# Scores turned by fp32 products with the identity in 64x64 tiles, output projection by rows in 64x64 tiles, and q, k, v ahead of the values

## The chip, the cores and the metric

The kernel runs on all 8 cores of one Trainium2 chip. The metric is device time in microseconds (us) of the slowest core; lower is better. The cores don't exchange data: each takes half of one of four images, and repeats the statistics of the whole image for itself.

## The reference, cut to what matters

The input is x of shape (4, 512, 512, 64), fp32. Two layers are added to it:

```python
x = x + window_attention(group_norm(x))   # windows of 8x8 pixels, 4 heads of 16
x = x + spectral_conv(group_norm(x))      # rfft2, 32x17 modes mixed, irfft2

# window_attention, x is (windows, 64 tokens, 64 channels)
x = x + modulator[None]
q, k, v = split(einsum('bnc,dc->bnd', x, w_qkv) + b_qkv)
attn = softmax(einsum('bhnd,bhmd->bhnm', q * scale, k))
out = einsum('bhnm,bhmd->bhnd', attn, v)
out = einsum('bnc,dc->bnd', out, w_proj) + b_proj
```

The second normalisation needs sums over the whole result of the first layer.

## The kernel before

There are four passes. Pass 1 reads all of x for the first statistics. Pass 2 does the attention, adds its result to x (x1), and takes the transform along the width of x1 down to a few modes. Pass 3 finishes the modes, pass 4 transforms back and writes the output. The change touches pass 2 alone (`pass2`, from L262), which is most of the time.

Pass 2 goes over 64 strips of 8 image rows. A strip has 64 windows and is done in 8 ticks of 8 windows each; an item is the work of one tick, 4 pairs of windows by 2. The program is unrolled and written by hand: every engine has its own `tick(s, c)` with strip s and tick c, and an engine does what stands in it in that order. Engines meet through semaphores alone: `wait_item(eng, sem, s, off, per, n)` waits for n items of strip s+off. The work of one item is spread over ticks: q, k, v in tick c, scores two ticks later, turning three, values four. The steps are:

- TensorE `project` (L414 q and k, L422 v) writes `qkv_banks`, two banks of PSUM, of which columns 0 to 383 of each are used. q and k go in 64x64 tiles with 128 columns, v in 64x64 tiles with 32 columns.
- ScalarE `spread` moves k to `k_sb` (L573) and v to `v_diag` (L580). VectorE `move_q` moves q to `q_sb` (L649), and waits for v_diag first. GpSimd `mask_k` makes `k_heads` (L714).
- TensorE `scores` (L438), 32x64 tiles. VectorE `less_maximum` takes the row maximum (L622) and subtracts it (L626), which gives `shifted`.
- TensorE `turn` (L454) transposes `shifted` in 8 pieces of 128x128, in transpose mode, into two banks. ScalarE `exponentials` (L550) takes one bank each, into `probs`.
- TensorE `values` (L471 values, L480 sums of the exponentials), 128x32 tiles. ScalarE `inverse_sums` takes ln (L561) and exp of its negative (L564). VectorE `normalise` (L640) writes `heads`.
- When a strip's heads are complete, TensorE `project_out` (L510) multiplies them by `w_out`, a matrix of 128x128 with two equal 64x64 blocks and zeros elsewhere, 4 products a tick for 4 ticks. VectorE `residual` (L663) adds x in 128x512 pieces.
- GpSimd `fold` makes sums and differences of the two halves of x1, TensorE `width_transform` (L496) uses them, ScalarE moves the result (L592). The output projection, the width transform and the last sums share one bank, `out_bank`.
- ScalarE squares x1 (L600), GpSimd adds the squares (L748) and the modulator (L737). SyncE issues all transfers.

TensorE's order in a tick is scores, values, width transform (ticks 2 and 4), q k v, turning, output projection (ticks 5, 6, 7 and 0). An fp32 product leaves two records in the trace, each with a weight load; a transpose leaves one.

Of the kernel before, what the change touches and what calls it, by code (L numbers as in the profile page):

```python
# [256 lines left out]
def pass2(nc, ext, x1, y1, stats1, sqsum, ones, S):  # L257
# [4 lines left out]
    UP = 2  # L262
    UN = CH // UP
    NU = NC * UN
# [9 lines left out]
    with ExitStack() as c:  # L274
# [7 lines left out]
        v_diag = sb("v_diag", [P, 4, CH * 2, 2, 2, HD])  # L282
# [3 lines left out]
        probs = sb("probs", [P, 2, CH, 2, 2, N])  # L286
# [21 lines left out]
        value_bank, out_bank = bank("value_bank"), bank("out_bank")  # L308
# [26 lines left out]
        def ended(c):  # L335

            return (-2, c - 5) if c >= 5 else (-3, c + 3)
# [10 lines left out]
        def _(sp):  # L348
# [16 lines left out]
            def body(s):  # L365
# [4 lines left out]
                if live(s, -3) and s - 3 < S // 2:  # L370

                    wait_item(sp, x1_ok, s, -3, NG, NG)
                    slot = (s - 3) % RING
                    sp.dma_start(x1[s - 3], xs[:, slot].rearrange("p r i a c -> p (r i a c)")).then_inc(stored[slot], 16)
# [26 lines left out]
        def _(pe):  # L401
# [42 lines left out]
            def turn(s, t):  # L444
                if not live(s, -1, t):
                    return

                wait_item(pe, shift_ok, s, -1, NC, t + 1)
                for u in range(UN):
                    wait_item(pe, probs_ok, s, -1, NU, UN * t + u - 1)  # L450
                    for j in range(UP):
                        for g in range(2):
                            o = (2 * j + g) * P
                            last = nc.tensor.transpose(turn_bank[u][:, o:o + P],  # L454
                                                       shifted[:, t % 2, g, UP * u + j].rearrange("p h n -> p (h n)"),
                                                       ident[:])
                    last.then_inc(turn_ps, 1)

            def values(s, t):
                if not live(s, -1, t):  # L460
                    return

                wait_item(pe, probs_ok, s, -1, NU, UN * t + UN)
                wait_item(pe, vd_ok, s, -1, NC, t + 1)
                wait_item(pe, heads_ok, s, -1, NC, t)

                for pair in range(CH):
                    for ab in range(2):
                        for g in range(2):
                            o = 64 * ab + 32 * g  # L470
                            nc.tensor.matmul(value_bank[o:o + 32, pair * N:pair * N + N],  # L471
                                             v_diag[:, t % 4, 2 * pair + g, ab].rearrange("p h k -> p (h k)"),
                                             probs[:, t % 2, pair, g, ab ^ (pair % 2), :], start=True, stop=True)
                for ab in range(2):
                    for g in range(2):
                        o = 64 * ab + 32 * g
                        first = probs[:, t % 2, 0, g, ab, :]
                        ends = 2 * P + (1 - 2 * ab) * N
                        every = bass.AP(first.tensor, first.offset, [list(first.ap[0]), [4 * P, 2], [ends, 2], [1, N]])
                        last = nc.tensor.matmul(value_bank[o:o + 32, CH * N:2 * CH * N],  # L480
                                                ones_diag[:].rearrange("p h k -> p (h k)"), every, start=True, stop=True)
                last.then_inc(value_ps, 1)

            def width_transform(s, half):
# [4 lines left out]
                wait_item(pe, x1_ok, s, -3, NG, NG)  # L489
                wait_item(pe, y_ok, s, -3, 2, half)  # L490
                for a in range(2):
                    for eo in range(2):
                        for r in range(2):
                            o = 32 * (2 * eo + r)
                            rows = slice(4 * half + 2 * r, 4 * half + 2 * r + 2)
                            last = nc.tensor.matmul(out_bank[o:o + 32, 0:2 * C], fwd_w[:, eo, a, :], folded[:, eo, rows, a, :],  # L496
# [3 lines left out]
            def project_out(s, c):  # L500
                off, g = ended(c)
                if g >= NG or not live(s, off):
# [3 lines left out]
                wait_item(pe, x1_ok, s, off, NG, g)  # L506
                wait_item(pe, y_ok, s, off - 1, 2, 2)
                for i in range(GRP):
                    tok = heads[:, (s + off) % 2, GRP * g + i].rearrange("p w j -> p (w j)")
                    last = nc.tensor.matmul(out_bank[:, i * P:(i + 1) * P], tok, w_out[:], start=True, stop=True)  # L510
                last.then_inc(out_ps, 1)

            def tick(s, c):
                scores(s, c - 2)
                values(s, c - 4)
                if c in (2, 4):
                    width_transform(s, c // 2 - 1)
                project(s, c)
                turn(s, c - 3)
                project_out(s, c)  # L520
# [13 lines left out]
            for k in range(GRP):  # L534
                last = nc.tensor.matmul(out_bank[:, 0:1], sum_sq[:, k * P:(k + 1) * P], ones[:],
# [5 lines left out]
        def _(act):  # L541
            def exponentials(s, t):
                if not live(s, -1, t):
                    return

                for u in range(UN):
                    unit = UN * t + u
                    wait_item(act, turn_ps, s, -1, NU, unit + 1)
                    wait_item(act, value_ps, s, -1, NC, t - 1)
                    nc.scalar.activation(probs[:, t % 2, UP * u:UP * u + UP].rearrange("p a g h n -> p (a g h n)"), turn_bank[u][:], ACT.Exp)\  # L550
# [15 lines left out]
            def spread(s, t):  # L566
# [5 lines left out]
                part = lambda lo, hi: qkv_banks[:].rearrange("p (b n) -> p b n", b=2)[:, :, lo:hi]  # L572
                nc.scalar.activation(k_sb[:, t % 2].rearrange("p o w n -> p o (w n)"), part(P, 2 * P), ACT.Identity,  # L573
                                     bias=b_in[:, 1:2]).then_inc(k_ok, 1)
                wait_item(act, value_ps, s, -1, NC, t - 3)
                for h in range(2):
                    rows = slice(64 * h, 64 * h + 64)
                    src = part(2 * P, 3 * P)[rows].rearrange("p b (m k) -> p b m k", k=HD)
                    dst = v_diag[rows, t % 4, :, :, h, :].rearrange("p m a k -> p a m k")
                    last = nc.scalar.activation(dst, src if h == 0 else src[:, ::-1], ACT.Copy)  # L580
                last.then_inc(vd_ok, 1)

            def tick(s, c):
                inverse_sums(s, c - 4)
                if c in (2, 4) and live(s, -3):
                    half = c // 2 - 1

                    wait_item(act, y_ps, s, -3, 2, half + 1)
                    slot = (s - 3) % 2
                    if half == 0 and s >= 5:  # L590
                        act.wait_ge(y_stored[slot], (s - 3) // 2 * 64)
                    nc.scalar.activation(width_modes[:, slot, half], out_bank[:, 0:2 * C], ACT.Copy).then_inc(y_ok, 1)  # L592
                spread(s, c)
                exponentials(s, c - 3)
                if 1 <= c < 5 and live(s, -3):
                    q = c - 1

                    wait_item(act, x1_ok, s, -3, NG, NG)
                    wait_item(act, sum_ok, s, -3, NG, q - 1)
                    nc.scalar.activation(sq[:, q % 2, :], xs[:, (s - 3) % RING, 2 * q:2 * q + 2].rearrange("p r i a c -> p (r i a c)"),  # L600
                                         ACT.Square).then_inc(sq_ok, 1)
# [13 lines left out]
        def _(dve):  # L615
            def less_maximum(s, t):
# [8 lines left out]
                wait_item(dve, turn_ps, s, -1, NU, UN * (t - 1))  # L625
# [4 lines left out]
            def normalise(s, t):  # L630
# [4 lines left out]
                if t == 0:  # L635
                    wait_item(dve, out_ps, s, -3, NG, NG)
# [7 lines left out]
            def move_q(s, t):  # L644
                if not live(s, -1, t):
# [4 lines left out]
                                        qkv_banks[:].rearrange("p (b n) -> p b n", b=2)[:, :, 0:P], b_q[:], None,  # L650
                                        ALU.add).then_inc(q_ok, 1)

            def residual(s, c):
                off, g = ended(c)
                if g >= NG or not live(s, off):
                    return

                wait_item(dve, out_ps, s, off, NG, g + 1)
                slot = (s + off) % RING
                if g == 0:  # L660
                    dve.wait_ge(loaded[slot], ((s + off) // RING + 1) * 16)
                row = xs[:, slot, 2 * g:2 * g + 2].rearrange("p r i a c -> p (r i a c)")
                nc.vector.tensor_tensor(row, out_bank[:], row, ALU.add).then_inc(x1_ok, 1)  # L663

            def tick(s, c):
                move_q(s, c - 1)
                normalise(s, c - 5)
# [4 lines left out]
                less_maximum(s, c - 2)  # L672

# [28 lines left out]
            nc.vector.tensor_copy(sqsum[:], out_bank[:, 0:1]).then_inc(sums_out, 1)  # L702
# [3 lines left out]
        def _(pool):  # L706
# [12 lines left out]
            def fold(s, off, g):  # L719
# [3 lines left out]
                wait_item(pool, x1_ok, s, off, NG, g + 1)  # L723
# [6 lines left out]

            def tick(s, c):
                if c % 2 == 0 and live(s, 0):
                    g, slot = c // 2, s % XT

                    pool.wait_ge(xt_loaded[slot], (s // XT + 1) * 16)
                    part = xt[:, slot, WG * g:WG * (g + 1)]
                    nc.gpsimd.tensor_tensor(part, part, mod_cur[:].unsqueeze(1).to_broadcast([P, WG, N]), ALU.add)\  # L737
                        .then_inc(xt_sum, 1)
                if c >= 6:
                    fold(s, -2, c - 6)  # L740
                elif c < 2:
                    fold(s, -3, c + 2)
                elif live(s, -3):
                    q = c - 2

                    wait_item(pool, sq_ok, s, -3, NG, q + 1)
                    wait_item(pool, sum_ok, s, -3, NG, q)
                    nc.gpsimd.tensor_tensor(sum_sq[:], sum_sq[:], sq[:, q % 2, :], ALU.add).then_inc(sum_ok, 1)  # L748
# [414 lines left out]
```

## Time and profile before

| | us |
|---|---|
| median of 3 runs (lowest, highest) | 3274.54 (3208.72, 3302.44) |
| the profiled execution | 3231.63 |
| its span on the slowest core, 7 | 3229.8 |
| spans of the 8 cores | 3198.3 to 3229.8 |

| engine of core 7 | busy us | share |
|---|---|---|
| TensorE matmul | 2940.3 | 91% |
| VectorE | 2171.5 | 67% |
| ScalarE | 1861.7 | 58% |
| GpSimd | 1477.0 | 46% |

Shares are means over four passes with different limits. Pass 2 lies between about 210 and 2850 us, so its own rows have to be read. Busy time of TensorE is modelled at its end, so the distance between the starts of two groups says more than their busy time. A group that starts late shows in brackets how long it was idle and what ended that. The records count as "issue" what waited for nothing that the profile shows.

### The profile page before, as it was taken

Reading aid. Unit: us, or ns where it says so; the run is one execution under the profiler, and the core shown is the slowest. Engines: PE = TensorE matmul, PEld = TensorE weight load, DVE = VectorE, ACT = ScalarE, POOL = GpSimd, SP = SyncE. Lnnn points to the kernel's source line nnn. Section 1 sums busy time; section 2 is a strip of 40 time slices with the busy share of each in tenths; the row PEclk is TensorE's granted clock in tenths of the full one; section 3 lists DMA queues with packets and bytes.
Section 4 is the critical chain, followed back from the end, with each engine's and each line's share of the span. In section 5 each row is a group of like instructions: output and inputs, shape, how many; then the busy total and the mean of one; then the engine's idle time right before and its main releaser. Section 6 shows DMA issues by size and latency. Waiting matters only on the chain. (4 is left out here: it accounts for less than half of the span.)

```text
span 3229.8 us, 160669 instructions; the slowest of 8 cores (3198.3 to 3229.8 us)
## 1 busy us (share of the span) xinstructions
PE 2940.3 (91%) x71806; PEld 2231.2 (69%) x71806; DVE 2171.5 (67%) x2664; ACT 1861.7 (58%) x4083; POOL 1477.0 (46%) x2052
## 2 busy tenths in 40 slices
PE   8868999999999999999999999999999999943889
PEld 1127777777787777777777777777888788722443
DVE  8966777776777777777767777777667766612454
ACT  5645666666666666666666666666656656601120
POOL 0003555555655555555555555555555555410000
PEclk9989999999999999999999999999889988966665
DMA  9972222222222222222211111111111111073778
GB/s 313 335 234 76 87 91 86 84 83 84 84 84 84 84 83 84 84 83 84 71 58 57 60 56 65 62 58 58 54 47 57 57 57 44 5 202 125 263 254 283
DMA packets 80300, 340.71 MB, mean 105 GB/s; under 512 B 28540, under 2 KB 38332, under 8 KB 42752
## 3 DMA queue, kind: packets, MB, share of 16 engines
q1 hardware_dynamic: 79616, 330.43, 30.2%
q8 instruction: 571, 9.36, 1.1%
q14 instruction: 113, 0.93, 0.1%
HBM read 258.55 MB, written 71.57 MB: 102 GB/s over the span
## 5 line engine op out<-in xcount | busy, mean ns | idle before, releaser
L714 POOL TENSOR_SCALAR k_heads<-k_sb,head_mask 128x256 f32<-128x256 f32 x1024 | 476.9, 478 | 807.8 <-ACT k_sb L573 807.7
L622 DVE TENSOR_REDUCE peak<-score_banks 128x16 f32<-128x1024 f32 x512 | 626.9, 1224 | 143.4 <-PE score_banks L438 126.2
L626 DVE TENSOR_TENSOR shifted<-score_banks,peak 128x1024 f32<-128x1024 f32 x512 | 626.8, 1224 | 17.6
L649 DVE TENSOR_SCALAR q_sb<-qkv_banks,b_q 128x256 f32<-128x256 f32 x512 | 247.8, 484 | 580.1 <-ACT v_diag L580 580.1
L438 PE MATMUL score_banks<-k_heads,q_sb 32*64 32x128 f32 x16384 | 580.8, 278 | 5.2 <-issue 4.2
L561 ACT ACTIVATE log_sum<-value_bank 128x256 f32<-128x256 f32 x512 | 196.6, 384 | 669.0 <-PE value_bank L480 669.0
L454 PE MATMUL turn_bank<-ident,shifted 128*128 128x128 f32 x4096 | 572.5, 284 | 8.5 <-issue 4.6
L550 ACT ACTIVATE probs<-turn_bank 128x512 f32<-128x512 f32 x1024 | 556.1, 594 | 16.4 <-PE turn_bank L454 4.0
L438 PEld LDWEIGHTS score_banks<-k_heads,q_sb 32*64 32x64 f32 x16384 | 453.1, 134 | 82.6 <-issue 51.5
L454 PEld LDWEIGHTS turn_bank<-ident,shifted 128*128 128x128 f32 x4096 | 447.7, 143 | 32.6 <-issue 8.2
L728 POOL TENSOR_TENSOR folded<-xs 128x256 f32<-128x256 f32 x512 | 362.8, 730 | 159.6 <-DVE xs L663 159.6
L737 POOL TENSOR_TENSOR xt<-xt,mod_cur 128x512 f32<-128x512 f32 x256 | 326.9, 1277 | 236.7 <-DMA xt<-in_x_t 236.7
L471 PE MATMUL value_bank<-probs,v_diag 128*32 128x64 f32 x16384 | 341.8, 224 | 70.8 <-ACT probs L550 66.2
L748 POOL TENSOR_TENSOR sum_sq<-sum_sq,sq 128x512 f32<-128x512 f32 x256 | 326.5, 1275 | 161.2 <-ACT sq L600 160.6
L580 ACT ACTIVATE v_diag<-qkv_banks 64x256 f32<-64x256 f32 x1024 | 380.6, 372 | 6.1
L471 PEld LDWEIGHTS value_bank<-probs,v_diag 128*32 128x32 f32 x16384 | 257.0, 111 | 176.5 <-ACT probs L550 126.4
L414 PE MATMUL qkv_banks<-xt,w_qk 64*64 64x128 f32 x8192 | 351.1, 287 | 21.6 <-POOL xt L737 18.3
L414 PEld LDWEIGHTS qkv_banks<-xt,w_qk 64*64 64x64 f32 x8192 | 223.8, 135 | 210.9 <-issue 209.1
L573 ACT ACTIVATE k_sb<-qkv_banks,b_in 128x256 f32<-128x256 f32 x512 | 243.0, 475 | 194.4 <-PE qkv_banks L422 194.4
L422 PE MATMUL qkv_banks<-w_v,xt 64*64 64x32 f32 x16384 | 328.3, 217 | 19.2 <-issue 19.2
L422 PEld LDWEIGHTS qkv_banks<-w_v,xt 64*64 64x64 f32 x16384 | 324.9, 137 | 20.5 <-issue 20.5
L480 PE MATMUL value_bank<-probs,ones_diag 128*32 128x256 f32 x4096 | 323.3, 386 | 1.0 <-issue 1.0
(122 smaller groups left out, 2757.1 us busy)
## 6 DMA issues: line engine op xcount, KB each, us to landing
p_x<-in_x SPq DMA_DIRECT2D x64, 1024.0 KB, 7.7
xt<-in_x_t SPq DMA_DIRECT2D x64, 1024.0 KB, 5.0
xs<-in_x SPq DMA_DIRECT2D x64, 1024.0 KB, 5.3
x<-xs SPq DMA_DIRECT2D x32, 1024.0 KB, 4.6
p_x<-x SPq DMA_DIRECT2D x32, 1024.0 KB, 9.7
out<-p_x SPq DMA_DIRECT2D x32, 1024.0 KB, 8.8
wt<-in_w_mix SPq DMA_DIRECT2D x8, 2176.0 KB, 30.1
y<-width_modes SPq DMA_DIRECT2D x128, 18.0 KB
```

The lines of the kernel that those rows point to most:

```text
L414: nc.tensor.matmul(qkv_banks[to:to + 64, o:o + P], w_qk[rows, i, 64 * ab:64 * ab + 64], tok[rows, odd::2, :], start=True, stop=True)
L422: last = nc.tensor.matmul(qkv_banks[to:to + 64, o:o + 2 * HD], tok[rows, pair, :], w_v[rows, h].rearrange("p g k -> p (g k)"), start=True, ...
L438: last = nc.tensor.matmul(score_banks[64 * half:64 * half + 64, o:o + P], q_sb[rows, t % 4, pair % 2, pair // 2, :], k_heads[rows, t % 4, ...
L454: last = nc.tensor.transpose(turn_bank[u][:, o:o + P], shifted[:, t % 2, g, UP * u + j].rearrange("p h n -> p (h n)"), ident[:])
L471: nc.tensor.matmul(value_bank[o:o + 32, pair * N:pair * N + N], v_diag[:, t % 4, 2 * pair + g, ab].rearrange("p h k -> p (h k)"), probs[:, ...
L550: nc.scalar.activation(probs[:, t % 2, UP * u:UP * u + UP].rearrange("p a g h n -> p (a g h n)"), turn_bank[u][:], ACT.Exp)\
L580: last = nc.scalar.activation(dst, src if h == 0 else src[:, ::-1], ACT.Copy)
L622: nc.vector.tensor_reduce(peak[:, t % 2, :], rows, axis=AX.X, op=ALU.max).then_inc(peak_ok, 1)
L626: nc.vector.tensor_tensor(shifted[:, t % 2].rearrange("p g w h n -> p (g w h) n"), rows, peak[:, t % 2, :].unsqueeze(2).to_broadcast([P, C ...
L714: last = nc.gpsimd.tensor_scalar(k_heads[:, c % 4, :, :, h, :].rearrange("p o w n -> p (o w) n"), k_sb[:, c % 2].rearrange("p o w n -> p ( ...
L728: last = nc.gpsimd.tensor_tensor(folded[:, eo, rows].rearrange("p r i c -> p (r i) c"), side(0), side(1), op)
L737: nc.gpsimd.tensor_tensor(part, part, mod_cur[:].unsqueeze(1).to_broadcast([P, WG, N]), ALU.add)\
```

## The change

- **Turning** (`turn`): each transpose of 128x128 becomes 4 fp32 products of 64x64 with the identity, which makes 32 products an item in place of 8 transposes. The two banks of `turn_bank` now hold the two halves of the rows, `probs` is laid out to match, and both exponentials follow one wait.
- **Output projection** (`project_out`): one image row of the strip a tick in all 8 ticks, in place of two rows a tick in 4 ticks. A product of 128x128 becomes 4 of 64x64 less the zero blocks, thus 8 products a tick with 64 columns, into the columns 384 to 511 of `qkv_banks` that were free. It waits for q of the item before to be moved. `residual` adds 128x256 pieces in every tick.
- **Order**: on TensorE scores, output projection, q k v, values, width transform (ticks 1 and 5), turning. On ScalarE squares (even ticks), k and v, inverse sums, width modes, exponentials. On VectorE residual, maximum and subtract, q, normalise. On GpSimd modulator and fold in even ticks, squares added in odd ones, k_heads in all.
- `v_diag` has 8 buffers in place of 4; for the second half of a strip the two 64-partition halves of values are swapped, so that the rows of `w_out` fit. The width transform has a bank of its own, `y_bank`.

```diff
             def turn(s, t):
...
                 wait_item(pe, shift_ok, s, -1, NC, t + 1)
-                for u in range(UN):
-                    wait_item(pe, probs_ok, s, -1, NU, UN * t + u - 1)
-                    for j in range(UP):
-                        for g in range(2):
-                            o = (2 * j + g) * P
-                            last = nc.tensor.transpose(turn_bank[u][:, o:o + P],
-                                                       shifted[:, t % 2, g, UP * u + j].rearrange("p h n -> p (h n)"),
-                                                       ident[:])
-                    last.then_inc(turn_ps, 1)
+                wait_item(pe, probs_ok, s, -1, 2 * NC, 2 * t)
+                for pair in range(CH):
+                    for g in range(2):
+                        for h in range(2):
+                            for half in range(2):
+                                rows, to, o = slice(64 * half, 64 * half + 64), slice(64 * h, 64 * h + 64), N * (2 * pair + g)
+                                last = nc.tensor.matmul(turn_bank[half][to, o:o + N], shifted[rows, t % 2, g, pair, h, :],
+                                                        ident[rows, rows], start=True, stop=True)
+                last.then_inc(turn_ps, 1)
...
             def project_out(s, c):
-                off, g = ended(c)
-                if g >= NG or not live(s, off):
+                off, r = ended(c)
+                if not live(s, off):
                     return
 
                 wait_item(pe, heads_ok, s, off, NC, NC)
-                wait_item(pe, x1_ok, s, off, NG, g)
-                wait_item(pe, y_ok, s, off - 1, 2, 2)
-                for i in range(GRP):
-                    tok = heads[:, (s + off) % 2, GRP * g + i].rearrange("p w j -> p (w j)")
-                    last = nc.tensor.matmul(out_bank[:, i * P:(i + 1) * P], tok, w_out[:], start=True, stop=True)
+                wait_item(pe, x1_ok, s, off, PS, r)
+                if live(s, -1, c - 1):
+                    wait_item(pe, q_ok, s, -1, NC, c)
+                for i in range(2):
+                    tok = heads[:, (s + off) % 2, 2 * r + i].rearrange("p w j -> p (w j)")
+                    for side in range(2):
+                        for half in range(2):
+                            rows, to = slice(64 * half, 64 * half + 64), slice(64 * side, 64 * side + 64)
+                            o = 512 * (half ^ side) + 3 * P + C * i
+                            last = nc.tensor.matmul(qkv_banks[to, o:o + C], tok[rows, to], w_out[rows, rows],
+                                                    start=True, stop=True)
                 last.then_inc(out_ps, 1)
 
             def tick(s, c):
                 scores(s, c - 2)
+                project_out(s, c)
+                project(s, c)
                 values(s, c - 4)
-                if c in (2, 4):
-                    width_transform(s, c // 2 - 1)
-                project(s, c)
+                if c in (1, 5):
+                    width_transform(s, c // 4)
                 turn(s, c - 3)
-                project_out(s, c)
...
             def tick(s, c):
+                if c % 2 == 0:
+                    square(s, c)
+                spread(s, c)
                 inverse_sums(s, c - 4)
...
-                spread(s, c)
+                if c in (1, 5):
+                    move_modes(s, c // 4)
                 exponentials(s, c - 3)
...
             def tick(s, c):
-                move_q(s, c - 1)
-                normalise(s, c - 5)
                 if c == 0:
                     residual(s - 1, NC - 1)
                 else:
                     residual(s, c - 1)
                 less_maximum(s, c - 2)
+                move_q(s, c)
+                normalise(s, c - 4)
```

TensorE's instructions in the middle of pass 2 in the kernel before, two ticks of which the second has an output projection; equal neighbours are counted, in program products and not records:

```order
L438 MATMUL score_banks<-k_heads,q_sb 64x128 x16
L471 MATMUL value_bank<-probs,v_diag 32x64 x16
L480 MATMUL value_bank<-probs,ones_diag 32x256 x4
L414 MATMUL qkv_banks<-xt,w_qk 64x128 x8
L422 MATMUL qkv_banks<-w_v,xt 64x32 x16
L454 MATMUL turn_bank<-ident,shifted 128x128 x8
L510 MATMUL out_bank<-w_out,heads 128x128 x4
L438 MATMUL score_banks<-k_heads,q_sb 64x128 x16
```

The same place in the changed kernel, whose lines are its own:

```order
L445 MATMUL score_banks<-k_heads,q_sb 64x128 x16
L522 MATMUL qkv_banks<-w_out,heads 64x64 x8
L421 MATMUL qkv_banks<-xt,w_qk 64x128 x8
L429 MATMUL qkv_banks<-w_v,xt 64x32 x16
L479 MATMUL value_bank<-probs,v_diag 32x64 x16
L488 MATMUL value_bank<-probs,ones_diag 32x256 x4
L462 MATMUL turn_bank<-ident,shifted 64x64 x32
L445 MATMUL score_banks<-k_heads,q_sb 64x128 x16
```

The output projection moved from behind turning to ahead of q and k, q, k, v moved ahead of values, and turning has 32 instructions in place of 8.

VectorE in the kernel before, one tick with an output projection:

```order
L649 TENSOR_SCALAR q_sb<-qkv_banks,b_q 128x256
L640 TENSOR_TENSOR heads<-value_bank,inv_sum 128x4x16x4
L663 TENSOR_TENSOR xs<-out_bank,xs 128x512
L622 TENSOR_REDUCE peak<-score_banks 128x16
L626 TENSOR_TENSOR shifted<-score_banks,peak 128x1024
```

And in the changed kernel, one tick as all are:

```order
L683 TENSOR_TENSOR xs<-qkv_banks,xs 128x2x2x64
L642 TENSOR_REDUCE peak<-score_banks 128x16
L646 TENSOR_TENSOR shifted<-score_banks,peak 128x1024
L669 TENSOR_SCALAR q_sb<-qkv_banks,b_q 128x256
L660 TENSOR_TENSOR heads<-value_bank,inv_sum 128x4x16x4
```

The residual stands first, behind the normalise of the tick before, and q is moved in its own tick.

## Rows read from the trace of the kernel before

**Rows 1.** The page, part 1: busy us, share and records of each engine

```profile
PE 2940.3 (91%) x71806; PEld 2231.2 (69%) x71806; DVE 2171.5 (67%) x2664; ACT 1861.7 (58%) x4083; POOL 1477.0 (46%) x2052
```

**Rows 2.** Busy time by stretch: stretch, its length, engines, then granted clock, DMA

```profile
core 7: us, PE busy (x) PEld busy (x) DVE busy (x) ACT busy (x) POOL busy (x), PEclk, DMA share, GB/s
330.00:2280.00 1950.00, 1858.69 (x53304) 1540.47 (x53296) 1397.83 (x1765) 1295.06 (x3038) 1129.81 (x1568) 1.00 0.22 75
2283.00:2413.00 130.00, 129.42 (x3241) 107.45 (x3234) 86.08 (x107) 78.07 (x185) 68.45 (x94) 0.82 0.16 54
```

**Rows 3.** Timeline of TensorE: start us, busy us, group, count, idle before

```profile
1604.61 1.10 PE L438 MATMUL score_banks<-k_heads,q_sb 32*64 32x128 f32 x32
1606.01 0.65 PE L471 MATMUL value_bank<-probs,v_diag 128*32 128x64 f32 x32 [0.30 <-ACT probs L550]
1606.48 0.61 PE L480 MATMUL value_bank<-probs,ones_diag 128*32 128x256 f32 x8
1607.03 0.67 PE L414 MATMUL qkv_banks<-xt,w_qk 64*64 64x128 f32 x16
1607.52 0.62 PE L422 MATMUL qkv_banks<-w_v,xt 64*64 64x32 f32 x32
1608.07 1.09 PE L454 MATMUL turn_bank<-ident,shifted 128*128 128x128 f32 x8
1609.09 1.10 PE L438 MATMUL score_banks<-k_heads,q_sb 32*64 32x128 f32 x32
...
1610.96 0.61 PE L480 MATMUL value_bank<-probs,ones_diag 128*32 128x256 f32 x8
1611.39 0.62 PE L496 MATMUL out_bank<-folded,fwd_w 128*32 128x128 f32 x16
1611.94 0.67 PE L414 MATMUL qkv_banks<-xt,w_qk 64*64 64x128 f32 x16
...
1614.00 1.10 PE L438 MATMUL score_banks<-k_heads,q_sb 32*64 32x128 f32 x32
...
1622.46 1.09 PE L454 MATMUL turn_bank<-ident,shifted 128*128 128x128 f32 x8
1623.39 1.06 PE L510 MATMUL out_bank<-w_out,heads 128*128 128x128 f32 x8
1624.37 1.10 PE L438 MATMUL score_banks<-k_heads,q_sb 32*64 32x128 f32 x32
1625.41 0.65 PE L471 MATMUL value_bank<-probs,v_diag 128*32 128x64 f32 x32
```

**Rows 4.** Timeline of all engines, ScalarE and VectorE of the same ticks

```profile
1607.17 0.38 ACT L561 ACTIVATE log_sum<-value_bank 128x256 f32<-128x256 f32 x1 [0.69 <-PE value_bank L480]
1607.58 0.42 ACT L564 ACTIVATE inv_sum<-log_sum 128x256 f32<-128x256 f32 x1
1608.20 0.47 ACT L573 ACTIVATE k_sb<-qkv_banks,b_in 128x256 f32<-128x256 f32 x1 [0.20 <-PE qkv_banks L422]
1609.35 1.09 ACT L550 ACTIVATE probs<-turn_bank 128x512 f32<-128x512 f32 x2
1609.36 0.48 DVE L649 TENSOR_SCALAR q_sb<-qkv_banks,b_q 128x256 f32<-128x256 f32 x1 [1.10 <-ACT v_diag L580]
1609.76 0.41 DVE L640 TENSOR_TENSOR heads<-value_bank,inv_sum 128x256 f32<-128x256 f32 x1
1610.26 1.22 DVE L622 TENSOR_REDUCE peak<-score_banks 128x16 f32<-128x1024 f32 x1
1611.52 1.22 DVE L626 TENSOR_TENSOR shifted<-score_banks,peak 128x1024 f32<-128x1024 f32 x1
```

**Rows 5.** Waits of TensorE, 330 to 2280 us: total us, times, longest

```profile
PE qkv_banks L422 <- issue: 16.6, 16, 2.5
```

**Rows 6.** Timeline of TensorE where the granted clock is lower

```profile
2329.48 1.27 PE L454 MATMUL turn_bank<-ident,shifted 128*128 128x128 f32 x8
2330.69 1.29 PE L438 MATMUL score_banks<-k_heads,q_sb 32*64 32x128 f32 x32
```

More of the change, by code:

```diff
@@ L581, in spread, with square @@
                 last.then_inc(vd_ok, 1)
+            def square(s, c):
+                off, g = folding(c)
+                if not live(s, off):
+                    return
+                wait_item(act, x1_ok, s, off, PS, 2 * g + 2)
+                wait_item(act, sum_ok, s, off, NG, g - 1)
+                nc.scalar.activation(sq[:, g % 2, :], xs[:, (s + off) % RING, 2 * g:2 * g + 2].rearrange("p r i a c -> p (r i a c)"),
+                                     ACT.Square).then_inc(sq_ok, 1)
@@ L583, in tick, with move_modes @@
+            def move_modes(s, half):
+                if not live(s, -3):
+                    return
+                wait_item(act, y_ps, s, -3, 2, half + 1)
+                slot = (s - 3) % 2
+                if half == 0 and s >= 5:
+                    act.wait_ge(y_stored[slot], (s - 3) // 2 * 64)
+                nc.scalar.activation(width_modes[:, slot, half], y_bank[:, 0:2 * C], ACT.Copy).then_inc(y_ok, 1)
             def tick(s, c):
+                if c % 2 == 0:
+                    square(s, c)
+                spread(s, c)
@@ L729, in fold, with add_square, add_modulator @@
                 last.then_inc(fold_ok, 1)
-            def tick(s, c):
[L732 to L748, printed above, removed]
+            def add_square(s, c):
+                off, g = folding(c - 1)
+                if not live(s, off):
+                    return
+                wait_item(pool, sq_ok, s, off, NG, g + 1)
+                wait_item(pool, sum_ok, s, off, NG, g)
+                nc.gpsimd.tensor_tensor(sum_sq[:], sum_sq[:], sq[:, g % 2, :], ALU.add).then_inc(sum_ok, 1)
+            def add_modulator(s, c):
+                if not live(s, 0):
+                    return
+                g, slot = c // 2, s % XT
+                pool.wait_ge(xt_loaded[slot], (s // XT + 1) * 16)
+                part = xt[:, slot, WG * g:WG * (g + 1)]
+                nc.gpsimd.tensor_tensor(part, part, mod_cur[:].unsqueeze(1).to_broadcast([P, WG, N]), ALU.add)\
+                    .then_inc(xt_sum, 1)
+            def tick(s, c):
+                if c % 2 == 0:
+                    add_modulator(s, c)
+                    fold(s, c)
+                else:
+                    add_square(s, c)
                 mask_k(s, c)
```

96 lines of the change are left out of this document (42 added, 54 removed).

## The prediction, made before the changed kernel ran

> **What bounds the kernel now.** I read the page first, then busy time by stretch, then the timeline of TensorE alone, then that of the engines it waits for. TensorE is busy for 2940.3 us, 91% of the span [rows 1]. The stretch from 330 to 2280 us, all of it pass 2, has TensorE busy for 1858.69 of 1950 us at a granted clock of 1.00, while VectorE has 1397.83 and ScalarE 1295.06 [rows 2]. The reader is to see that TensorE has little air and the two others have a quarter or more.
>
> The timeline shows where the air is. Ticks come in three kinds [rows 3]. A plain one runs from scores at 1604.61 to scores at 1609.09: 4.48 us. In it the step from scores to values is 1.40, of which 0.30 is a wait for the exponentials. A tick with the width transform takes 4.91 (1609.09 to 1614.00). In a tick with the output projection, turning takes 0.93 (1622.46 to 1623.39), the projection 0.98 (to 1624.37), and scores 1.04 (to 1625.41) with no wait behind them; with values 0.47 and 0.54, q and k 0.49 and v 0.55 that is 5.00. A strip has 2 plain, 2 width and 4 projection ticks: 8.96 + 9.82 + 20.00 = 38.8 us.
>
> The plain tick waits because of a ring between two engines [rows 3, 4]: v ends (turning starts 1608.07), k_sb starts at 1608.20, and the exponentials, behind it and v_diag, at 1609.35; they end at 1610.44, values can start some 0.05 later, and the next q, k, v stand behind values. The turned scores lie ready; ScalarE comes to them late because k and v stand ahead.
>
> From 330 to 2280 us there are 53304 matmul records [rows 2]. A strip has 1088: per tick 32 scores, 16 + 32 for q, k, v, 32 + 8 values, 8 turning, and per strip 32 each for width and output. So 49.0 strips in 1950 us are 39.8 each, 1.0 above the clean strip. Part of that 1.0 are waits laid to "issue", 16.6 us of them ahead of the v projection alone [rows 5].
>
> **The change, part by part.** Let a tick be T and start with the scores.
>
> *Turning.* 8 records of 128x128 go, 64 records of 64x64 with 64 columns come (32 fp32 products, two records each). This operation is not in the trace. Its neighbours [rows 3]: values with 64 columns and 128x32 tiles, 32 records in 0.47, 14.7 ns each with no change of tile shape behind them; v projection in the same 64x64 tiles with 32 columns, 32 in 0.55, 17.2 ns, and a change behind. What a change of shape costs is read from turning itself: 0.93 before another 128x128 group, 1.02 before scores, so 0.09; less that, the v projection is at 14.4. Upper neighbour: q, k in 64x64 tiles with 128 columns, 16 in 0.49, 30.6 ns. Lower bound 13.4: at the end of width the change costs 0.12 (its 16 records of 128 columns take 0.55, while the 8 of 256 columns ahead of it, the same work with no change behind, take 0.43), and 0.55 - 0.12 = 0.43 for 32. The new record has the weights of the v projection and the columns of values, and both stand at 14; I take 14: 64 x 14 = 0.90, + 0.12 for the change = 1.02. Turning costs what it did. The bounds are 13.4 and 30.6.
>
> *Output projection.* Per strip 32 records of 128x128 (4 x 0.98 = 3.9 us) go; 16 of 64x64 per tick come, 16 x 14 = 0.22. It stands directly ahead of q, k, v in the same tile shape and adds no change of shape.
>
> *Order.* q, k, v now stand ahead of values. ScalarE gets k and v of this tick while values and turning run, and the exponentials are needed only behind the next tick's scores, output and q, k, v: 1.04 + 0.22 + 1.04 = 2.30 us of cover from the end of turning, against 0.13 + 1.09 = 1.22 needed. The wait of 0.30 goes; were the cover gone it would be up to 0.30 on 4 ticks of 8 again.
>
> TensorE's tick: scores 1.04, output 0.22, q and k 0.49, v 0.55, values 0.47 and 0.54, turning 1.02 = 4.33. Width twice a strip adds 0.43 + 0.55 - 0.54 = 0.44. Strip: 8 x 4.33 + 0.88 = 35.5, against 38.8: 3.3 us less.
>
> *What is late next.* Output projection of row r+1 waits for the residual of row r, and on VectorE the residual stands behind maximum, subtract, q and normalise, where normalise waits for ScalarE's inverse, which stands behind k and v. From the start of the output projection: 0.22 + 1.04 to the end of v, 0.13 to k_sb, 1.15 until ScalarE is past v_diag (1608.20 to 1609.35), 0.41 from ln to exp and 0.42 for it, 0.03 over, 0.41 normalise, 0.41 residual (a 128x256 operation like normalise), 0.05 back = 4.27 [rows 4]. VectorE alone: from scores' start 1.17 to the maximum, then 1.26 + 1.22 + 0.40 (q) + 0.40 + 0.41 = 4.86, less 1.17 is 3.69 of work. Both are under 4.33, the first by 0.06 only. Queued behind a late residual are the next maximum (free at 1.17 of the next tick) and the fold on GpSimd.
>
> *Small edits.* v_diag gets 8 buffers, the squares and the adds of squares spread over even and odd ticks, stores of x1 go out half a strip later, and y gets its own bank: ScalarE's sum is 1.15 + 0.83 + 1.09 + 0.32 (half a square) = 3.4 of 4.33, so these are hidden; without that slack a square would cost 0.63 on each even tick. The strip's next load of xs has three strips of ring ahead of it.
>
> *Instructions.* Records per tick go from 136 to 204 (turning +56, output +12 on average). If the 1.0 us per strip that the clean strip doesn't hold follows the count, it becomes 1.5: 0.5 back.
>
> **Sum.** 3.3 - 0.5 = 2.8 us for each of 64 strips = 179. Against the profiled execution's own 3231.63 us that is 3053. I add 0.03 a tick (15 us) for the tie with the second ring: 3068. The median of the runs shown, 3274.54, is 43 above the profiled one and the three runs span 94 us, so 3085 is taken, not quite half of the way.
>
> **Rivals.**
> *A, records dearer than the neighbours (slower).* The new record is the first with both 64 weights and 64 columns, and an array that can't hide the one behind the other, or turns row groups poorly, pays per record. Place: turning and output, 80 records a tick. The gain of 2.8 us a strip is spent at 2.8 / 640 = 4.4 ns, so at 18.4 ns; at a middle between 14 and 30.6, 22 ns, the tick is 4.97 and the time 3068 + 0.64 x 512 = 3396. Against it: q, k at 30.6 have twice the columns, and two neighbours with half of its load each start every 14 ns. Chance 0.12; at its lower end (18 ns) it is "no change".
> The Trainium skill, TensorE: Matmul & The Clock Gate, section "Wait — 56ns, not 53.3ns?", says that start-to-start never drops below about 25 ns however few the columns. This case's trace differs: 14.7 ns over 32 records of values [rows 3]. By that page's floor the 80 records would cost 80 x 11 = 880 ns a tick more, and the time would be 3068 + 450, about 3520.
> *B, the granted clock (slower).* In 2283 to 2413 us the clock is 0.82, and 3241 records in 130 us are 24.9 per us against 27.3 at 1.00 [rows 2]; turning takes 1.21 there (2329.48 to 2330.69) against 1.02, 1.18 times [rows 6]. The new tick has no wait that hides it, so a whole strip would be 35.5 x 1.18 = 41.9, 6.4 more. Should the denser stream and 64 real products in place of a pass-through hold it there in 2.8 / 6.4 = 44% of pass 2, the gain is gone; throughout, it is 3068 + 64 x 6.4 = 3478. Against it: the turned operand meets an identity, mostly zeros, and the output projection has half the products. Chance 0.06.
> The Trainium skill, same page, section "Seeing it yourself", tells of a current limiter at 13/16 of the clock once three cores of a die run dense matmuls, depending on the data. This case's trace agrees in the level, 0.82 [rows 2].
> *C, the second ring binds (smaller gain).* Four hand-overs of 0.08 more each make it 4.6: (4.6 - 4.36) x 512 = 123 on top of 3068, about 3190. For it: the margin is 0.06. Chance 0.15.
> *D, fetch (smaller gain).* If stalls grow three times, 1.0 to 3.0 a strip, 96 us more than summed: 3165. For it: waits of "issue" ahead of the group of 32 short records [rows 5]. Chance 0.10.
> Forecast, 3085: 0.57.
>
> **How the numbers follow.** The forecast alone spans 3020 (13.4 ns, no more stalls) to 3130. C and D reach 3200, A begins near 3230. So 2990 to 3230 leaves about 0.18 out, nearly all above. Faster by over 2%, about what a measurement of this kernel can tell, means under 3209: forecast 0.57, most of C and D 0.18, a little of A = 0.76. Within 2%: 0.12. Slower: 0.12, A's upper part and B.
>
> **What would show it.** Right: TensorE's plain tick near 4.35 with no wait ahead of values; turning's step 1.0 for 64 records; output 0.22; TensorE about 106,600 records (71806 + 28672 + 6144); VectorE idle only for scores and inverse, briefly. Wrong: turning's step at 1.4 or more (A); clock under 0.95 in the middle of pass 2 (B); output projection waiting for xs of the residual (C); "issue" waits in total over 150 us (D). Strips over 38 us would make the prediction wrong.

## The result and the profile after

The changed kernel takes 4005.28 us in the median of 4 runs (3994.82 to 4011.3) against 3241.63 us of the kernel before in its 4 runs (3208.55 to 3302.44). The ratio is 1.248, 95% interval 1.243 to 1.253: it is 25% slower. Two of those four runs of the kernel before (3274.54 and 3302.44), and some runs below, fell into a slower state of the chip: ratios and the times of the experiments are taken from the runs outside it. The profiled execution spans 4009.5 us, where 3229.8 stood before.

The page of the changed kernel, lines of its parts 1, 2, 3 and 5; the first row answers to [rows 1]:

```profile
PE 3157.8 (79%) x106622; PEld 2372.9 (59%) x106622; DVE 2223.9 (55%) x2920; ACT 1864.2 (46%) x4083; POOL 1471.6 (37%) x2052
...
PEclk9988899999998799999997999999999999996665
...
q8 instruction: 844, 13.83, 1.5%
...
L642 DVE TENSOR_REDUCE peak<-score_banks 128x16 f32<-128x1024 f32 x512 | 627.1, 1225 | 822.6 <-PE score_banks L445 822.6
L462 PE MATMUL turn_bank<-ident,shifted 64*64 64x64 f32 x32768 | 697.7, 230 | 236.6 <-issue 235.2
...
L445 PE MATMUL score_banks<-k_heads,q_sb 32*64 32x128 f32 x16384 | 640.5, 286 | 107.5 <-issue 105.4
```

The records are the 106,600 that were forecast. But no engine is full: TensorE fell from 91% to 79%, VectorE waits 822.6 us for scores, and TensorE itself waits for "issue", for no semaphore; such a wait is called a stall from here on. On this page these waits ahead of the seven TensorE groups of pass 2 (turning 235.2, scores 105.4, values 102.1, v 102.3, sums 31.2, q and k 39.0, output 43.3) come to 658.5 us.

The timeline of TensorE of the changed kernel answers to [rows 3]:

```profile
1600.58 0.46 PE L522 MATMUL qkv_banks<-w_out,heads 64*64 64x64 f32 x16
1600.86 0.62 PE L421 MATMUL qkv_banks<-xt,w_qk 64*64 64x128 f32 x16
1601.30 0.62 PE L429 MATMUL qkv_banks<-w_v,xt 64*64 64x32 f32 x32
1601.85 0.65 PE L479 MATMUL value_bank<-probs,v_diag 128*32 128x64 f32 x32
1602.32 0.61 PE L488 MATMUL value_bank<-probs,ones_diag 128*32 128x256 f32 x8
1602.86 1.16 PE L462 MATMUL turn_bank<-ident,shifted 64*64 64x64 f32 x64
1603.95 1.10 PE L445 MATMUL score_banks<-k_heads,q_sb 32*64 32x128 f32 x32
1604.98 0.46 PE L522 MATMUL qkv_banks<-w_out,heads 64*64 64x64 f32 x16
1605.27 0.40 PE L421 MATMUL qkv_banks<-xt,w_qk 64*64 64x128 f32 x8
1606.05 0.45 PE L421 MATMUL qkv_banks<-xt,w_qk 64*64 64x128 f32 x8 [0.39 <-issue]
1606.27 0.67 PE L429 MATMUL qkv_banks<-w_v,xt 64*64 64x32 f32 x32
1606.87 0.65 PE L479 MATMUL value_bank<-probs,v_diag 128*32 128x64 f32 x32
1607.34 0.61 PE L488 MATMUL value_bank<-probs,ones_diag 128*32 128x256 f32 x8
1607.88 0.92 PE L462 MATMUL turn_bank<-ident,shifted 64*64 64x64 f32 x47
1609.68 0.47 PE L462 MATMUL turn_bank<-ident,shifted 64*64 64x64 f32 x17 [0.87 <-issue]
```

Two things are to be seen. A tick without a stall, 1600.58 to 1604.98, takes 4.40 us; 4.33 was forecast. And the stalls cut anywhere through a group, at even distances: from 1606.05 to 1609.68 TensorE starts 8 + 32 + 32 + 8 + 47 = 127 records, and the next piece begins 3.63 us after the first. In the stretch 800 to 2400 us, the groups of the timeline laid end to end give 319 distances between waits of "issue" of 0.25 us or more: four of five hold 126 or 127 records and most of the rest two, three or four times as many, the median is 4.06 us, the shortest tenth ends at 3.60. A record is two instructions (a weight load and a product), so 126.5 records are 253 instructions, and with the few waits between them 256. Such a run of 256 instructions is called a block.

The queue of instructions says the same from the other side: 844 packets and 13.83 MB against 571 and 9.36 MB on the page of before:

```profile
q8 instruction: 571, 9.36, 1.1%
```

The 34816 new records are 69632 instructions, 272 times 256; the packets grew by 273, of 16 KB each. The Trainium skill, Runtime: NRT & Kernel Launch, section "Instruction fetch mechanics", says that an engine's instructions come in blocks of 16 KiB, 256 instructions, one fetched while another runs, and that a block's edge is mostly hidden. This case's trace agrees on the block; its edge is mostly hidden before the change and not after it.

The trace also has the time of every packet of that queue, and this shows directly what TensorE waits for. From 400 to 2700 us the changed kernel has 461 stalls of over 0.25 us, and each ends shortly after a packet of 16 KB has landed: 1.38 us in the median, 1.23 to 1.55 in the middle nine tenths. The kernel before and those of the experiments with turning or the order changed have medians of 1.36 to 1.43. Where one packet lies between two stalls (381 times), it starts 1.31 us after the end of the first, is 1.03 us under way, and the second stall ends 1.38 us after it landed (medians). The part that varies most is the first: 1.25 us where data moved at under 20 GB/s in the 1.3 us behind the first stall, 2.44 where it was over 150 GB/s. With the 1.25 the three come to 3.66 us, close to the shortest tenth of the distances.

### The profile page after: what moved, and what is told of

The parts are those of the page before. It is cut to its first block and busy times, and to the rows that moved or that the text cites. A ratio compares the mean times of both kernels' runs of the same rounds, so it can differ in the third digit from the quotient of the medians.

```text
span 4009.5 us, 230303 instructions; the slowest of 8 cores (3974.7 to 4009.5 us)
## 1 busy us (share of the span) xinstructions
PE 3157.8 (79%) x106622; PEld 2372.9 (59%) x106622; DVE 2223.9 (55%) x2920; ACT 1864.2 (46%) x4083; POOL 1471.6 (37%) x2052
## 3 DMA queue, kind: packets, MB, share of 16 engines
q1 hardware_dynamic: 79616, 330.43, 24.2%
q8 instruction: 844, 13.83, 1.5%
## 5 line engine op out<-in xcount | busy, mean ns | idle before, releaser
L642 DVE TENSOR_REDUCE peak<-score_banks 128x16 f32<-128x1024 f32 x512 | 627.1, 1225 | 822.6 <-PE score_banks L445 822.6
L462 PE MATMUL turn_bank<-ident,shifted 64*64 64x64 f32 x32768 | 697.7, 230 | 236.6 <-issue 235.2
L462 PEld LDWEIGHTS turn_bank<-ident,shifted 64*64 64x64 f32 x32768 | 594.7, 141 | 472.5 <-issue 426.5
L445 PE MATMUL score_banks<-k_heads,q_sb 32*64 32x128 f32 x16384 | 640.5, 286 | 107.5 <-issue 105.4
L445 PEld LDWEIGHTS score_banks<-k_heads,q_sb 32*64 32x64 f32 x16384 | 484.4, 137 | 170.0 <-issue 133.7
L479 PE MATMUL value_bank<-probs,v_diag 128*32 128x64 f32 x16384 | 384.0, 230 | 104.6 <-issue 102.1
L429 PE MATMUL qkv_banks<-w_v,xt 64*64 64x32 f32 x16384 | 375.1, 221 | 102.6 <-issue 102.3
L660 DVE TENSOR_TENSOR heads<-value_bank,inv_sum 128x256 f32<-128x256 f32 x512 | 217.5, 425 | 381.9 <-ACT inv_sum L576 381.9
L429 PEld LDWEIGHTS qkv_banks<-w_v,xt 64*64 64x64 f32 x16384 | 360.7, 141 | 116.0 <-issue 115.6
L488 PE MATMUL value_bank<-probs,ones_diag 128*32 128x256 f32 x4096 | 361.4, 404 | 31.3 <-issue 31.2
L522 PE MATMUL qkv_banks<-w_out,heads 64*64 64x64 f32 x8192 | 260.1, 238 | 49.4 <-issue 43.3
```

What stands on the lines that cost most here:

```text
L429: last = nc.tensor.matmul(qkv_banks[to:to + 64, o:o + 2 * HD], tok[rows, pair, :], w_v[rows, h].rearrange("p g k -> p (g k)"), start=True, ...
L445: last = nc.tensor.matmul(score_banks[64 * half:64 * half + 64, o:o + P], q_sb[rows, t % 4, pair % 2, pair // 2, :], k_heads[rows, t % 4, ...
L462: last = nc.tensor.matmul(turn_bank[half][to, o:o + N], shifted[rows, t % 2, g, pair, h, :], ident[rows, rows], start=True, stop=True)
L642: nc.vector.tensor_reduce(peak[:, t % 2, :], rows, axis=AX.X, op=ALU.max).then_inc(peak_ok, 1)
```

## The experiments

Theory F, fetch: a block of 256 TensorE instructions comes no faster than one in some 3.6 to 4.1 us. The rivals are A, the 64x64 records are dear in the array, and O, the new order makes the stalls. In the kernels with turning in other tiles the layout of `probs`, and what reads it, follows; those lines are left out below.

**Turning alone undone** in the changed kernel.

```diff
-                        for h in range(2):
-                            for half in range(2):
-                                last = nc.tensor.matmul(turn_bank[half][to, o:o + N], shifted[rows, t % 2, g, pair, h, :], ident[rows, rows], ...)
+                        o = (2 * (pair % 2) + g) * P
+                        last = nc.tensor.transpose(turn_bank[pair // 2][:, o:o + P], shifted[:, t % 2, g, pair], ident[:])
```

> The changed kernel with turning alone undone: 8 transposes of 128x128 an item, in the place and with the waits of the changed kernel; the output projection in 64x64 tiles and the order stay. Theory F (the instruction stream of TensorE is delivered no faster than about 62 a us, two instructions for each record, and that is what bounds the changed kernel): 148 records a tick are 296 instructions, 4.75 us a tick, so 512 x (6.65 - 4.75) = 970 us less than the changed kernel, about 3050 to 3120, and so a little faster than the kernel before. Rival O (the new order or its second ring makes the waits): the order is still there, so it stays within 100 us of 4005. Rival A (the 64x64 records are dear in the array): what is left has a quarter of them, so it falls too, to some 3080; this run doesn't separate A from F.

Measured: 3296.39 us, ratio to before 1.025 (1.023 to 1.027). That is 709 us less than the changed kernel, so order and output projection together make 80 us, a tenth of the loss, and O falls. But it is slower than the kernel before, where F expected it faster, at 3050 to 3120. F was put as a steady 62 instructions a us, 4.75 us a tick; the stretch 330 to 2280 us has 55194 records, which is 5.23 us a tick. Blocks don't come steadily: the stalls come less often here than in the changed kernel, and some are long.

```profile
1603.55 1.09 PE L445 MATMUL score_banks<-k_heads,q_sb 32*64 32x128 f32 x28
1606.73 0.43 PE L445 MATMUL score_banks<-k_heads,q_sb 32*64 32x128 f32 x4 [2.09 <-issue]
```

**The opposite: turning alone changed** in the kernel before.

```diff
-                for u in range(UN):
-                    wait_item(pe, probs_ok, s, -1, NU, UN * t + u - 1)
...
-                            last = nc.tensor.transpose(turn_bank[u][:, o:o + P], shifted[...], ident[:])
-                    last.then_inc(turn_ps, 1)
+                wait_item(pe, probs_ok, s, -1, NU, UN * t)
+                ... 32 products of 64x64, as in the changed kernel
+                last.then_inc(turn_ps, 2)
```

> The kernel before with turning alone changed to 32 fp32 products of 64x64; order and output projection are those of before. Theory F: 192 records a tick are 384 instructions, 6.15 us a tick at 62.5 a us, so 3240 + 512 x (6.15 - 4.97) = 3845 us, some 19% slower than before. Rival O: the order is that of before, so it stays near 3240. Rival A: the turning group itself would have to take 2.2 us in place of 1.0 when no wait stands in it.

Measured: 3905.9 us, ratio 1.215 (1.212 to 1.218). Of the 25% this one edit makes 21, and F's 3845 was 61 us short. The waits of TensorE in this kernel, 800 to 2400 us (total us, times, longest), and turning where no stall stands in it:

```profile
PE turn_bank L455 <- issue: 127.5, 110, 3.8
```

```profile
1627.10 1.14 PE L455 MATMUL turn_bank<-ident,shifted 64*64 64x64 f32 x64
1628.17 1.16 PE L510 MATMUL out_bank<-w_out,heads 128*128 128x128 f32 x8
```

From start to start that is 1.07 us for the 64 records, where rival A needed 2.2. The changed kernel has 1.09 (1602.86 to 1603.95), and its stalls cut scores, values, q, k and v too, which the change left as they were. This sets A aside.

**Turning by fp32 products of 128x128**: more work in the array, a quarter of the records.

```diff
-                        last = nc.tensor.transpose(turn_bank[pair // 2][:, o:o + P], shifted[:, t % 2, g, pair], ident[:])
+                        last = nc.tensor.matmul(turn_bank[pair // 2][:, o:o + P], shifted[:, t % 2, g, pair], ident[:], start=True, stop=True)
```

> The changed kernel with turning by 8 fp32 products of 128x128 with the identity, 16 records an item in place of 64 of 64x64. The array does more: 16 x 107 ns = 1.7 us against 1.0. Theory F: 156 records are 312 instructions, 5.0 us a tick; the clean tick is 4.35 + 0.8 = 5.15, so about 5.2 us and 3280 us. If what costs is that turning is a real fp32 product and no pass-through (clock or array), it stays at 4000 or goes above.

Measured: 3529.84 us, ratio 1.098 (1.095 to 1.100), 475 us less than the changed kernel. Its timeline of TensorE:

```profile
1604.41 2.05 PE L460 MATMUL turn_bank<-ident,shifted 128*128 128x128 f32 x16
1606.40 1.10 PE L445 MATMUL score_banks<-k_heads,q_sb 32*64 32x128 f32 x32
...
1609.71 2.05 PE L460 MATMUL turn_bank<-ident,shifted 128*128 128x128 f32 x16
```

Turning takes 1.99 us in place of 1.09, the clean tick 5.30 (1604.41 to 1609.71) in place of 4.40, and yet the kernel is faster, because it has 156 records a tick in place of 204. So the time doesn't go by what the group takes without a stall. The run also sets aside the thought that a real product in place of a pass-through lowers the clock: its granted clock is 0.99 from 330 to 2280 us. The expected 3280 was added up wrongly: 5.2 us a tick is 0.23 over the 4.97 of before, 512 times, which is some 3350 and not 3280; the clean tick came out 0.15 longer, as a record took 124 ns and not 107, and the width transform, 0.11 a tick, had been left out.

**The order alone.** Turning in transposes and the output projection in products of 128x128, 2 a tick.

```diff
-                            o = 512 * (half ^ side) + 3 * P + C * i
-                            last = nc.tensor.matmul(qkv_banks[to, o:o + C], tok[rows, to], w_out[rows, rows], ...)
+                    o = 512 * i + 3 * P
+                    last = nc.tensor.matmul(qkv_banks[:, o:o + P], tok, w_out[:], start=True, stop=True)
```

> The changed kernel with turning in 8 transposes and the output projection in products of 128x128, 2 a tick: only the order, the spreading over ticks and the banks are changed against the kernel before. Theory F: 136 records a tick as before, 4.35 us of delivery; the array needs 4.33 - 0.22 + 0.50 + a change of shape 0.1 = 4.7, so about 4.85 a tick with stalls, 3180 us, 2% faster than before. Rival O: 4000.

Measured: 3210.26 us, ratio 0.998 (0.997 to 0.999), no change to speak of where 3180 was expected. Its timeline, one tick:

```profile
1604.46 1.10 PE L445 MATMUL score_banks<-k_heads,q_sb 32*64 32x128 f32 x32
1605.49 0.71 PE L516 MATMUL qkv_banks<-w_out,heads 128*128 128x128 f32 x4
1606.14 0.67 PE L421 MATMUL qkv_banks<-xt,w_qk 64*64 64x128 f32 x16
...
1609.21 1.10 PE L445 MATMUL score_banks<-k_heads,q_sb 32*64 32x128 f32 x32
```

The wait for the exponentials is gone, as forecast, and the gain is paid back: two products a tick take 0.65 us, 8 x 0.65 = 5.2 a strip, where 4 x 0.98 = 3.9 stood. The clean strip is 8 x 4.75 + 0.88 = 38.9, against 38.8; the expectation had left the 0.88 of the width transform out. So of the 80 us of the first run nearly all come with the output projection in 64x64 tiles, whose records are 12 more a tick, and none with the order.

**Instructions by themselves.** 1024 products of 2 columns ahead of TensorE's loop in the kernel before.

```diff
             pe.wait_ge(weights_set, SET_STEPS)
+            for k in range(256):
+                for h in range(2):
+                    for half in range(2):
+                        rows, to = slice(64 * half, 64 * half + 64), slice(64 * h, 64 * h + 64)
+                        nc.tensor.matmul(turn_bank[half][to, 0:2], ident[rows, rows], ident[rows, 0:2], start=True, stop=True)
```

> The kernel before, with 1024 fp32 products of 64x64 tiles and 2 columns (2048 records, 4096 instructions) put ahead of TensorE's loop of pass 2, with no semaphore, no operand that changes and only two loads under way. Theory F: 4096 instructions at 62 a us are 66 us, in bursts of about 128 records at 13 to 15 ns each with a wait of issue between them, one burst each 4.1 us. Rival A: the records go evenly, 27 to 30 us in all at 14 ns, or one even larger step.

Measured: 3275.91 us in one run, against 3208.48 of the kernel before, 67 more. The timeline of TensorE, and a stretch of it with the granted clock:

```profile
231.70 4.64 PE L531 MATMUL turn_bank<-ident 64*64 64x2 f32 x164 [11.34 <-DVE sum_sq L699]
238.46 3.59 PE L531 MATMUL turn_bank<-ident 64*64 64x2 f32 x128 [2.11 <-issue]
246.02 3.59 PE L531 MATMUL turn_bank<-ident 64*64 64x2 f32 x128 [3.98 <-issue]
250.57 45.71 PE L531 MATMUL turn_bank<-ident 64*64 64x2 f32 x1626 [0.96 <-issue]
```

```profile
core 6: us, PE busy (x), PEclk, DMA share, GB/s
250.00:296.00 46.00, 44.60 (x1624) 0.50 0.02 5
```

The total of these products, 64 us, is F's 66, but for another reason in most of it. Three stalls stand exactly 128 records apart, 256 instructions with no waits among them, while the first loads are under way. Then 1624 records go evenly, 28 ns each, at a granted clock of 0.50, which is 1.2 GHz. At that pace a block lasts 3.6 us and is never waited for, with the DMA engines 2% busy. So a block can be had in 3.6 us with the DMA engines quiet; whether faster, this run can't say, and it separates F from A only in the three stalls.

**More data on the DMA engines.** Two more loads of 1 MB per strip in the changed kernel, into a buffer that nobody reads.

```diff
+                if s < S:
+                    for i in range(2):
+                        if s:
+                            sp.wait_ge(spare_in[i], 16 * s)
+                        sp.dma_start(spare[:, i], ext["x"][s]).then_inc(spare_in[i], 16)
```

> The changed kernel with two more loads of 1 MB for each strip into a buffer that nobody reads. If instruction blocks come late because they share the DMA engines with data, doubling the data makes the stalls longer: at 3 MB more or less than 2 to 3 MB a strip now, the tick goes from 6.65 to 7.5 or more and the time to 4400. If a block has a latency of its own, the time stays within 100 us of 4005.

Measured: 4207.14 us, ratio to before 1.311 (1.305 to 1.317), 5% over the changed kernel, between the 4400 expected if blocks are late by sharing the DMA engines and the 100 us around 4005 expected if their time is their own. The DMA queues of this kernel:

```profile
q1 hardware_dynamic: 98048, 464.66, 31.1%
q8 instruction: 844, 13.83, 1.4%
```

With 134 MB more data (330.43 before) and the same blocks, the distances between stalls, taken as above, have their shortest tenth at 3.67 us as before (3.60), while the median goes from 4.06 to 4.39. Part of a block's time is its own; loads add to it. A long stall of the changed kernel, 831.66 to 834.60 us, shows how. From 828.5 to 832.1 us its DMA queues carry 143 packets of data and none of instructions; from 832.1 to 833.2 the packet of instructions comes, and data is all but still. A line of the DMA queues of either window:

```profile
q1 hardware_dynamic: 143, 1.05, 72.5%
```

```profile
q8 instruction: 1, 0.02, 5.3%
```

**What all of them show together.** The work of a block is the clean tick, width included, by 126.5 over the records of a tick. The stall is the sum over TensorE's waits for "issue" from 400 to 2700 us. The packets are those of the instruction queue on the page.

| kernel | records a tick | packets | clean tick us | work of a block us | stall us (times) | time us |
|---|---|---|---|---|---|---|
| order alone | 136 | 572 | 4.86 | 4.5 | 37 (40) | 3210 |
| before | 136 | 571 | 4.85 | 4.5 | 32 (43) | 3217 |
| turning by products of 128x128 | 156 | 652 | 5.41 | 4.4 | 59 (61) | 3530 |
| turning undone | 148 | 620 | 4.45 | 3.8 | 204 (198) | 3296 |
| before, turning in 64x64 | 192 | 795 | 4.9 | 3.2 | 372 (349) | 3906 |
| changed | 204 | 844 | 4.51 | 2.8 | 465 (477) | 4005 |

Stalls follow the work of a block: few at 4.4 us and over, many under 4. They don't follow the records alone, as 148 a tick stall more than 156. The packets follow the records closely: 12, 20, 56 and 68 more a tick, with two instructions a record, make 48, 80, 224 and 272 blocks in 512 ticks, and the pages have 49, 81, 224 and 273 more. The clean tick of the fifth row is an estimate, from the kernel before and 0.07 for turning.

No version here beats the kernel before clearly. One with 64x128 tiles for the output projection (140 records a tick) was not tried, nor was one that adds instructions without records, which would show the block by instructions and not by records. What makes a packet's start late, other than that data moved then, stays open.

## Why the prediction was wrong

- **TensorE's own work: near.** Turning as 64 records takes 1.09 us (forecast 1.02), output 0.28 (0.22), q and k 0.44 (0.49), the whole tick 4.40 (4.33). The wait ahead of values is gone. The clean strip is 8 x 4.40 + 0.88 = 36.1 against 38.8, 2.7 us less; 3.3 was forecast.
- **"If the 1.0 us per strip that the clean strip doesn't hold follows the count, it becomes 1.5": the step that failed.** The sum took 0.5 us a strip for it. Measured, a strip takes 8 x 6.68 = 53.4 us against 36.1 clean, 17.3 more and not 1.5. Stalls don't grow with the count. They are what a block takes to arrive less what TensorE does meanwhile. Before, a block holds 126.5 of 136 records, 4.5 us of work, and covers an arrival of 3.6 to 4.1 us; only late ones show. After, it holds 126.5 of 204, 2.8 us, and nearly every one shows. The tick this gives is 204 / 126.5 x 4.06 = 6.55 us. The row by stretch that answers to [rows 2] has 59560 records in 1950 us, 292 ticks of 6.68:

```profile
core 6: us, PE busy (x) PEld busy (x) DVE busy (x) ACT busy (x) POOL busy (x), PEclk, DMA share, GB/s
330.00:2280.00 1950.00, 1562.01 (x59560) 1272.45 (x59556) 1072.20 (x1460) 966.43 (x2263) 839.18 (x1168) 0.92 0.18 62
```

- **Rival D had the place and not the size.** It named fetch and the waits of "issue", and priced them at three times, 96 us, with a chance of 0.10 and on the side of a smaller gain. Its sign was over 150 us of such waits; there are 658.5. The 16.6 us of [rows 5] were the sign of a cover almost used up, not of a small cost. What was missing was the price of a block beside the work over it.
- **Rival A: its place was right, its cause wrong.** The new records are not dear; 17 ns each where nothing stalls (1.09 / 64). The "issue" waits fall among them because they are the most numerous.
- **Rival B: its sign came, for the most part without its cost.** Granted clock is 0.92 here, 1.00 in [rows 2]. Part of that is a level of 0.81, as in [rows 2, 6], which this core had for some 450 of the 1950 us. A stretch with much of it has 3123 records in 100 us, no fewer than the 3054 that 100 us of the whole stretch hold, so it cost nothing that shows while blocks set the pace; core 2, which never had it, spans 3993.7 us, 16 less:

```profile
400.00:500.00 100.00, 86.16 (x3123) 70.24 (x3119) 55.86 (x77) 50.63 (x119) 43.83 (x61) 0.84 0.21 69
```

  The other part B didn't have: after a long stall the clock drops further. The timeline of TensorE, and its stretches, after a stall of 2.94 us:

```profile
831.33 0.33 PE L462 MATMUL turn_bank<-ident,shifted 64*64 64x64 f32 x5
834.60 1.26 PE L462 MATMUL turn_bank<-ident,shifted 64*64 64x64 f32 x59 [2.94 <-issue]
835.78 1.98 PE L445 MATMUL score_banks<-k_heads,q_sb 32*64 32x128 f32 x32
837.70 0.70 PE L522 MATMUL qkv_banks<-w_out,heads 64*64 64x64 f32 x16
```

```profile
830.00:834.00 4.00, 1.66 (x73) 1.07 (x66) 2.81 (x5) 1.92 (x5) 2.16 (x3) 1.00 0.53 172
834.00:838.00 4.00, 3.40 (x103) 2.96 (x106) 0.17 (x1) 1.08 (x2) 0.00 (x0) 0.69 0.64 248
```

  Scores take 1.92 us in place of 1.03 at a mean granted clock of 0.69, a stretch partly at the lower level, 1.2 GHz. The long stall stands where the DMA engines move 172 to 248 GB/s.
- **Rival C didn't come.** The output projection waited for the residual 5.5 us in all.
- **The sum** from the profiled spans, 780 us: 0.34 less a tick (4.85 to 4.51), -174; waits of "issue" 658.5 less some 35 of before, +623; the groups whose work is unchanged are busy longer (scores 580.8 to 640.5, v 328.3 to 375.1, values 341.8 to 384.0, sums 323.3 to 361.4), +187; turning 697.7 busy against 512 x 1.16, +104. That is 740; these busy times overlap a little, so 40 us are left unassigned. The last two terms, 291 together, are not the clock alone. A group that a stall cuts in two shows two modelled ends: turning cut behind 47 records takes 0.92 + 0.47 = 1.39 where the whole one takes 1.16. If each of the 696 stalls in these groups adds the same 0.23, that is 160 of the 291, an estimate; the rest is the lower clock's, and how much of it would have been a stall at full clock is not known.

## What to carry to other kernels

Count an engine's instructions as a resource with a rate of its own: of TensorE's blocks of 256, or 128 records, there came one in 4.14 us on average in the changed kernel (126.5 x 1950 / 59560), and in 3.6 us or less only in the shortest tenth of the distances. So an average much under 32 ns a record was not had over any long stretch. Splitting a transpose into small tiles can be free in the array and still lose, if it multiplies records. When a profile shows a few waits for "issue", divide the work by the blocks before adding instructions: a stall that is rare may be a cover that just holds.

## What the runs showed that was not expected

- Turning by products of 128x128, whose group takes 1.99 us, beats turning by 64x64, whose group takes 1.09, by 3530 us against 4005: it has a quarter of the records.
- The kernel before had almost no room: at 148 records a tick in place of 136, with 0.4 us less work in it, stalls went from 32 to 204 us.
- Data traffic only adds to a block's time: 134 MB more of loads moved the median distance between stalls by 0.33 us and left the shortest tenth within 0.07.
- A stall can be tied to its packet in the trace: it ends 1.38 us after 16 KB of instructions have landed, in the median of 461.
- Idle time from stalls costs twice: the waits, and the lower granted clock behind the long ones, 0.69 in the stretch shown.
